# FFN of an adaLN block: 79 page blocks in three phases in place of 94 expert blocks in two

## The diff under test

Each expert has one region of rows in a single buffer, sixteen full pages of 128 rows and one to spare, filled over all four batches. The FFN has 79 blocks in three phases of 17, 16 and 46, for the pages that are full after two batches, after three, and the rest. A table that VectorE works out and TensorE lays along one row (`plan`, `take_table`) gives expert and page of each block; SyncE loads the page number and the place of the gate pair into registers for its two transfers. The open pages are filled up with blank rows by sixteen transfers before the last phase; the blank rows for surplus blocks are written earlier. Weights and b1 come in one copy, with three and four buffers. `down` adds b2 through a one-hot matrix. ScalarE scales the results. The router work of the last batch is spread over blocks 3 to 22, blocks 0 and 1 start within the last attention steps, the first half is added up in blocks 71 to 78, and GpSimd adds up the last three tiles.

```diff
+PHASES = [17, 16, 46]
+FROM = [0, 17, 33]
+BLOCKS = sum(PHASES)
+FIRST_HALF = FROM[2] + 47 - PHASES[0]
...
-XT, YR, GR = 8, 32, 4
+XT, YR, GR, W1R, W2R = 16, 32, 4, 3, 4
...
+TAIL = {2: ("n", UNITS - 1), 4: ("wo", B - 1, 1), 6: ("table", 1), 11: ("ln2", B - 1), 13: ("logit", B - 1),
+        16: ("count", B - 1), 21: ("table", 2)}
+SENDS = {B - 2: [n for n in range(2 * HP + 1)], B - 1: [0, 1, 2, 3, 4, 6, 7, 9, 10, 12, 13, 15, 16, 16, 16, 16, 18]}
+SENDS_LATER = [2, 8, 10, 12, 16]
+GIVEN_FIRST = 6
+ADD_UP = 71
+BY_POOL = 3
...
         y_all = vo[1][:, :, :, :].rearrange("p g i d -> p (g i d)")
         y_sb = [y_all[:, n * E:(n + 1) * E] for n in range(YR)]
         ot_all = ot[:, :, :].rearrange("p n s -> p (n s)")
-        qk_all = qk[:, :, :, :].rearrange("p u m s -> p (u m s)")
...
             def load_tile(J):
-                g, j = divmod(J, TILES)
-                if j == 0:
-                    sp.wait_ge(scattered[g], 16 * 2 * QT * TOPK)
...
+                for phase in range(3):
+                    if J == FROM[phase]:
+                        sp.wait_ge(owner_ready, 3 * phase + 3)
+                        for b in ((0, 1), (2,), (3,))[phase]:
+                            sp.wait_ge(scattered[b], 16 * QT * TOPK)
+                if J == FROM[2]:
+                    sp.wait_ge(filled, 16 * NX)
+                    sp.wait_ge(cleared, 16 * 8)
                 if J >= XT:
                     sp.wait_ge(up_mm, J - XT + 1)
-                part = xg[g][j * 128:(j + 1) * 128, :]
-                sp.dma_start_transpose(out=xt[J % XT], in_=part[:, 0:E].bitcast(f16)).then_inc(ld_xt[J % XT], 16)
-                if J >= XT:
-                    sp.wait_ge(meta_here, J - XT + 1)
-                sp.dma_start(meta[J % XT].bitcast(u32), part[:, E:ROW // 2]).then_inc(ld_meta[J % XT], 16)
...
+                page = sp.value_load(owner[0:1, 1, J:J + 1], min_val=0, max_val=NX * (PAGES + 1) + PHASES[2] - 1)
+                sp.dma_start_transpose(out=xt[J % XT], in_=xg_pages[ds(page, 1), :, 0:E].squeeze(0).bitcast(f16)).then_inc(ld_xt[J % XT], 16)
+                pair_at = sp.value_load(owner[0:1, 2, J:J + 1], min_val=E // 2, max_val=E // 2 + NX - 1)
+                sp.dma_start(back[:, J, :], xg_pages[ds(page, 1), :, :].squeeze(0).rearrange("p (c two) -> p c two", two=2)[:, ds(pair_at, 1), :].squeeze(1)).then_inc(ld_xt[J % XT], 16)
...
+            def fill(e):
+                row = sp.value_load(fill_at[0:1, e:e + 1], min_val=0, max_val=NX * REGION - 128)
+                sp.dma_start(xg[ds(row, 128), :], blank).then_inc(filled, 16)
...
-            for J in range(GROUPS * TILES):
+            for J in range(BLOCKS):
+                if J == FROM[2]:
+                    sp.wait_ge(fill_ready, 1)
+                    for e in range(NX):
+                        fill(e)
                 load_tile(J)
...
-                if J == ADD_UP - 2:
-                    sp.wait_ge(mid_free, JOB_DONE[("wo", B - 1, 1)])
-                    for n in range(2 * QT):
-                        load_rows(0, n)
+            sp.wait_ge(mid_free, JOB_DONE[("wo", B - 1, 1)])
+            for n in range(2 * QT):
+                load_rows(0, n)
...
+            def down(J):
+                if J >= 2:
+                    pe.wait_ge(y_ev, J - 1)
+                else:
+                    pe.wait_ge((pt_a, pt_b)[J], (STEPS, copies_by_dve(STEPS))[J])
+                if J in FROM:
+                    pe.wait_ge(mid_free, JOB_DONE[("table", FROM.index(J))])
+                if J == 0:
+                    pe.wait_ge(b2_here, 16)
+                pe.wait_ge(gelu_done, J * FT + FT)
+                dst = bank[2 + J % 2][:, 0:E]
+                mm(dst, hot[:, J:J + 1].broadcast_to([2 * NX, 128]), b2_rows, start=True, stop=False)
+                for f in range(FT):
+                    cols = slice(f * 128, (f + 1) * 128)
...
+                elif i == 3:
+                    up(1)
...
+                if g == STEPS + 2:
+                    up(0)
+            for J in range(2, BLOCKS + FLAG):
                 if J in TAIL:
                     job_on_pe(TAIL[J])
-                if J >= FLAG:
-                    down(J - FLAG)
+                if J < BLOCKS:
+                    up(J)
+                down(J - FLAG)
...
+            def output_rows(J):
+                act.wait_ge(down_mm, J + 1)
+                act.wait_ge(ld_xt[J % XT], 32 * (J // XT + 1))
+                if J >= YR:
+                    act.wait_ge(given[J % YR], 16 * (J // YR))
+                elif J == 0:
+                    act.wait_ge(pv_mm, UNITS)
+                A(y_sb[J % YR], bank[2 + J % 2][:, 0:E], ACT.Copy, scale=gate_of[:, J, 1:2]).then_inc(y_ev, 1)
...
+            for J in range(BLOCKS + FLAG):
                 if J in TAIL:
                     job_on_act(TAIL[J])
-                if J == 8:
+                if J < BLOCKS:
+                    gelu(J)
+                if J >= FLAG:
+                    output_rows(J - FLAG)
...
+            def slots_of(b, part):
                 each = [128, QT, TOPK, NX]
                 if part == 0:
-                    step(v.tensor_tensor(rank[:, n, :, :], rank[:, n, :, :],
-                                         first_row[:, :].unsqueeze(1).broadcast_to([128, QT, NX]), ALU.add))
-                    step(v.tensor_tensor(onehot[:, n, :, :, :], onehot[:, n, :, :, :],
-                                         rank[:, n, :, :].unsqueeze(2).broadcast_to(each), ALU.mult))
+                    step(v.tensor_tensor(onehot[:, :, :, :], onehot[:, :, :, :],
+                                         rank[:, :, :].unsqueeze(2).broadcast_to(each), ALU.mult))
                 else:
-                    step(v.tensor_reduce(slot_f[:, :, :], onehot[:, n, :, :, :], axis=AX.X, op=ALU.add))
-                    v.tensor_copy(slot[:, 2 * g + n, :, :], slot_f[:, :, :]).then_inc(slots_ready, 1)
+                    step(v.tensor_reduce(slot_f[:, :, :], onehot[:, :, :, :], axis=AX.X, op=ALU.add))
+                    v.tensor_copy(slot[:, b, :, :], slot_f[:, :, :]).then_inc(slots_ready, 1)
...
+            def plan(phase, part):
+                wide = 2 * NX if phase == 2 else NX
+                page_at = num[:, 2 * NX:3 * NX]
+                place = num[:, 5 * NX + QT * TOPK:5 * NX + QT * TOPK + 1]
+                if part == 0:
+                    if phase == 0:
+                        whole(pages[:, 0:NX], count[:, 1, :], -63.5)
+                        whole(ceil_half[:, :], count[:, 1, :], 63.5)
+                    elif phase == 1:
+                        whole(pages[:, 0:NX], count[:, 2, :], -63.5)
+                        step(v.tensor_tensor(pages[:, 0:NX], pages[:, 0:NX], done_by[:, 0, :], ALU.subtract))
+                    else:
+                        whole(pages[:, NX:2 * NX], count[:, B - 1, :], 63.5)
+                        step(v.tensor_tensor(ceil_half[:, :], ceil_half[:, :], done_by[:, 1, :], ALU.max))
+                        step(v.tensor_tensor(pages[:, NX:2 * NX], pages[:, NX:2 * NX], ceil_half[:, :], ALU.subtract))
+                        step(v.tensor_tensor(pages[:, 0:NX], ceil_half[:, :], done_by[:, 1, :], ALU.subtract))
+                elif part == 1:
+                    step(v.tensor_tensor_scan(upto[:, 0:wide], ones[:, 0:wide], pages[:, 0:wide], 0.0, ALU.mult, ALU.add))
+                    step(v.tensor_tensor(first[:, 0:wide], upto[:, 0:wide], pages[:, 0:wide], ALU.subtract))
+                    step(v.tensor_tensor(base[:, 0:NX], page_at, first[:, 0:NX], ALU.subtract))
+                    if phase:
+                        step(v.tensor_tensor(base[:, 0:NX], base[:, 0:NX], done_by[:, phase - 1, :], ALU.add))
+                    if phase == 2:
+                        step(v.tensor_tensor(base[:, NX:2 * NX], page_at, first[:, NX:2 * NX], ALU.subtract))
+                        step(v.tensor_tensor(base[:, NX:2 * NX], base[:, NX:2 * NX], ceil_half[:, :], ALU.add))
+                    step(v.tensor_scalar(base[:, wide:wide + 1], upto[:, wide - 1:wide], -1.0, float(NX * (PAGES + 1)), ALU.mult, ALU.add))
+                    if phase < 2:
+                        step(v.tensor_scalar(first[:, 0:NX], first[:, 0:NX], -1.0, float(PHASES[phase]), ALU.mult, ALU.add))
+                        step(v.scalar_tensor_tensor(done_by[:, phase, :], first[:, 0:NX], 0.0, pages[:, 0:NX], ALU.max, ALU.min))
+                    if phase == 1:
+                        step(v.tensor_tensor(done_by[:, 1, :], done_by[:, 1, :], done_by[:, 0, :], ALU.add))
+                elif part == 2:
+                    step(v.tensor_scalar(grid[:, 0:wide], upto[:, 0:wide], place, None, ALU.is_le))
+                    step(v.tensor_tensor(first[:, 0:wide], base[:, 1:wide + 1], base[:, 0:wide], ALU.subtract))
+                    step(v.tensor_tensor(first[:, 0:wide], first[:, 0:wide], grid[:, 0:wide], ALU.mult))
+                    step(v.reduce_sum(found[:, 1:2], first[:, 0:wide], AX.X))
```

(241 more changed lines are left out.)

287 lines of the change are left out of this document (96 added, 191 removed).

## The program it belongs to

```python
x = L0_attn_x                                  # (4, 512, 128)
h = _layernorm(x) * (1 + ca) + sa
x = x + ga * attention(h)                      # 16 heads of 64, causal, rotary
h = _layernorm(x) * (1 + cb) + sb
logits = -sum((h[:, :, None, :] - keys) ** 2, -1) + einsum('bld,ed->ble', h, rw) + rb   # 16 experts
topv, topi = top_k(logits, 4)
w = softmax(topv)
hidden = gelu(einsum('bld,efd->blef', h, w1) + b1, approximate=False)      # 512 wide
exp_out = einsum('blef,edf->bled', hidden, w2) + b2
x = x + gb * sum(w[..., None] * take_along_axis(exp_out, topi[..., None], 2), 2)
```

## Where the time went without the edit

| | |
|---|---|
| median of 3 runs | 723.81 us (721.9 to 725.76) |
| the profiled execution | 720.06 us |
| its span in the trace | 718.2 us |
| TensorE busy | 619.2 us (86%) |
| VectorE busy | 503.7 us (70%) |
| GpSimd busy | 400.2 us (56%) |
| ScalarE busy | 392.8 us (55%) |
| mean granted TensorE clock | 0.952 |

### One profiled run, no edit

How to read it: one execution, slowest core, us unless ns; L and a number is a source line. 1 busy time by engine, 2 the same in 40 slices (tenths; PEclk the granted TensorE clock), 3 DMA queues, 4 the chain that set the end, 5 groups by cost and what they waited for, 6 DMA issues and landing times. The chain is left out here.

```text
span 718.2 us, 15967 instructions
## 1 busy us (share of the span) xinstructions
PE 619.2 (86%) x5142; PEld 419.5 (58%) x5142; DVE 503.7 (70%) x1377; ACT 392.8 (55%) x1180; POOL 400.2 (56%) x417
## 2 busy tenths in 40 slices
PE   4689999999999999999998999578699999997760
PEld 3245565565465565464464574467588888886650
DVE  4576876858567958568978677366767777777746
ACT  4276666657646757646666756324355555553420
POOL 0766454666533666543568887235277777773330
PEclk9699999999999999999999999799699999999995
DMA  7127342453321311111222221112145343373214
GB/s 246 45 82 152 96 133 82 123 118 111 102 67 67 100 45 60 60 59 46 74 73 75 78 87 55 48 33 58 28 99 101 93 95 90 91 198 68 69 37 147
DMA packets 95080, 62.70 MB, mean 87 GB/s; under 512 B 59940, under 2 KB 77492, under 8 KB 94870
## 3 DMA queue, kind: packets, MB, share of 16 engines
q1 hardware_dynamic: 88918, 50.27, 25.3%
q0 software_dynamic: 6080, 11.41, 5.3%
HBM read 20.08 MB, written 20.16 MB: 56 GB/s over the span
## 5 line engine op out<-in xcount | busy, mean ns | idle before, releaser
L726 ACT ACTIVATE p_sb<-pair,row_max 128x128 f32<-128x128 f32 (+3 forms) x256 | 132.6, 527 | 55.8 <-DVE row_max L921 55.4
L921 DVE TENSOR_REDUCE row_max<-pair 128x2 f32<-128x256 f32 (+3 forms) x128 | 104.9, 819 | 46.3 <-PE pair L580 45.4
L1275 POOL TENSOR_TENSOR raw<-raw,rope 128x512 f32<-128x512 f32 x64 | 88.3, 1380 | 84.3 <-DMA rot_s<-raw 84.1
L1337 POOL DMA_INDIRECT yk<-vo,row_now x94 | 94.7, 1007 | 55.6 <-DVE vo L1176 28.1
L1280 POOL TENSOR_TENSOR qk<-raw,rot_s 128x512 f32<-128x512 f32 x64 | 82.9, 1295 | 76.4 <-PE pair L580 57.0
L577 PE MATMUL pair<-qk 64*128 64x384 f32 (+3 forms) x512 | 106.1, 492 | 5.2 <-DVE vo L897 4.0
L431 PE MATMUL pair<-vo,p_sb 128*128 128x128 f16 x376 | 72.0, 227 | 37.2 <-DVE pt_all L1210 35.4
L592 PE MATMUL turned<-ident,p_sb 128*128 128x128 f32 x640 | 95.6, 280 | 9.1 <-ACT pt_all L735 5.4
L592 PEld LDWEIGHTS turned<-ident,p_sb 128*128 128x128 f32 x640 | 72.0, 142 | 32.6 <-ACT p_sb L726 15.2
L805 ACT ACTIVATE rot_s<-pair,b_now 128x128 f32<-128x128 f32 x184 | 52.5, 367 | 66.0 <-PE pair L433 65.9
L805 ACT ACTIVATE raw<-pair,b_now 128x128 f32<-128x128 f32 x192 | 54.7, 367 | 56.3 <-PE pair L433 54.7
(11 more groups left out here) (195 smaller groups left out, 1185.3 us busy)
## 6 DMA issues: line engine op xcount, KB each, us to landing
rot_s<-raw SPq DMA_DIRECT2D x128, 128.0 KB, 2.0
xg<-fw SPq DMA_DIRECT2D x14, 384.0 KB, 3.9
stage<-in_w SPq DMA_DIRECT2D x16, 256.0 KB, 3.2
fw<-in_w SPq DMA_DIRECT2D x16, 256.0 KB, 3.2
ot<-yk SPq DMA_DIRECT2D x8, 256.0 KB, 3.7
qk<-yk SPq DMA_DIRECT2D x8, 256.0 KB, 4.9
xg<-in_spare SPq DMA_DIRECT2D x2, 752.0 KB, 7.6
vo<-xg SPq DMA_TRANSPOSE x94
```

Source lines behind the costliest of these rows:

```text
L726: A(p_sb[i][a][:, 0:n], pair[i % 2][:, a, 0:n], ACT.Exp, bias=row_max[u % 2][:, k:k + 1], scale=-1.0, accum_out=row_sum[u % 2][:, k:k + 1] ...
L921: v.tensor_reduce(row_max[u % 2][:, 2 * i:2 * i + 2], pair[i % 2][:, :, 0:(i + 1) * 128], axis=AX.X, op=ALU.min).then_inc(maxed, 1)
L1275: g.tensor_tensor(raw[m][:, :], raw[m][:, :], rope[:, 0, :], ALU.mult).then_inc(cos_done, 1)
L1337: g.indirect_dma_start(out=yk[group], out_offset=bass.IndirectOffsetOnAxis(ap=row_now[:, J % YR:J % YR + 1], axis=0), in_=y_sb[J % YR], in ...
```

## A guess before measuring

The prediction took TensorE to set the pace behind the attention, with blocks 1.96 us apart. Savings of 29 + 7 + 6 + 3 = 45 us from 723.8 gave 679 us, range 658 to 702.

## Timing with the edit

The kernel now needs 7.2% more time.

The changed kernel takes 775.68 us (median of 4 runs, 772.65 to 778.29), the kernel before 722.86 us (720.38 to 725.76): a ratio of 1.072, 95% interval 1.068 to 1.077. It is 53 us slower, with 15 blocks fewer. The profiled execution took 772.65 us, with a span of 770.8 us.

The account below looks back on a forecast made before the run.

Parts of the forecast that it names:

- likeliest case: Whole kernel: savings of 29, 7, 6 and 3 us, 45 in all, give 679 us; faster by over 0.5% had chance 0.93.
- rival: Last phase's 46 tiles: at 2.5 us each SyncE sets the pace, 25 us more before hiding, about 695; no separate chance.
- strongest way to slower: Last phase: SyncE at 4 us a tile adds 94 us, about 770, some 740 after hiding; slower had chance 0.04.
- sixteen fills: Ahead of the last phase: SyncE issues them as well, named among what works against the gain, without a size of their own.
- The sums of the first half: Eight sums make two blocks each last 5.58 us, not 3.92, 13 us in all; about half, 7 us, comes back.
- largest term: Stage behind the attention: dropping 15 of 94 blocks at 1.96 us each saves 29 us, all on the path.
- spread router work: Last batch's router chain, 500 to 520 us: about 12 us are lost; in pieces half, 6 us, comes back.
- three tiles on GpSimd: Final sums: three move to GpSimd, at 1.04 us for the reduction alone, saving 3 us.

## Review

### Why the prediction was wrong

The main cause of the slowdown is the time that SyncE spends on each tile. The changed kernel loads the page and the place of the gate pair into registers for each tile, and SyncE's queue then needs 3.1 us a tile where the block needs 1.9 on TensorE. With these addresses as constants and nothing else changed the kernel took 699.4 us instead of 775.7, 3.4% below the kernel before instead of 7.2% above it.

- **The likeliest case left SyncE out.** The prediction summed what TensorE and VectorE would save, 45 us, and put the two register loads of a tile into a rival, at 2.5 us a tile and 695 us. That step failed: it had seen that SyncE stood at 1.83 us against a block of 1.96, so that any 0.13 us more would make SyncE the pace, and yet gave no term for two loads. They and the addresses cost 1.26 us a tile: 0.46 for each load and 0.34 for the addresses, since with the loads kept and the addresses constant a tile took 2.76 us and with neither 1.84.
- **The rival was too small as well.** It charged 25 us for the 46 tiles of the last phase and took some 9 back for what the buffers hide. But the queue was behind from the 18th tile on, for 62 tiles, as the second phase too has to wait for its scatter (its first tile was loaded at 495.46 us) and begins with nothing loaded ahead, and the buffers hid next to nothing: 1.18 us more on the mean for each of 62 tiles (3.14 us against 1.96 with the addresses constant) are, as an estimate, 73 us, and 76.3 were measured.
- **That 4 us a tile gave nearly the right time is luck.** The prediction's strongest way to slower was about 770 us, 740 after hiding. The measured 775.7 us lie near the first figure, but at 3.1 us a tile, over 62 tiles, and with the costs of the fills and of the sums, for which it had no term.
- **The fills got no price.** The prediction named sixteen fills ahead of the last phase. They took 20.5 us of the queue, and TensorE waited 24.0 us there. With constants for the tiles alone the fills still took 20.8 us and the wait 17.4; constants for them as well brought the time from 699.4 to 688.3 us, the fills to 10.8 us and the wait to 4.2.
- **The sums of the first half.** The prediction expected 7 of the 13 us back that these cost before. It did not see that SyncE now asks for their rows behind its last tile. VectorE stood 26.4 us at the first sum and held back the weights of the following block. With the sums behind the last block and the rest unchanged the kernel took 758.8 us in a single run, 16.9 less; with all of SyncE's addresses constant, 673.5 against 688.3 us, 14.8 less. With the sums in the blocks and SyncE's addresses constant VectorE still stood 16.0 us at the first sum, so the order of the requests costs this without slow loads. Asking for the rows earlier, with the sums left in the blocks, was not run.
- **The savings came to their sum, though not term by term.** With SyncE's addresses constant and the sums last the kernel took 673.5 us, 49 us below the kernel before, where the prediction had added up 45 and forecast 679. Its largest term, fifteen blocks of 1.96 us, fits the blocks of 1.92 us that the constants leave, with the scaling on ScalarE. That the total fits so well is in part luck. The sums give nothing back there: from the end of the last `down` to the end of the execution 35.2 us pass, against 21.1 in the kernel before, since the sums now stand in that time. And the first `down` starts at 460.4 us in place of 470.8, a gain that had no term. What the spread router work and the three tiles on GpSimd gave was not measured by itself.

Added up: 76.3 us by the tiles' registers, 11.1 by the fills' and 14.8 by the place of the sums are 102 us, which turn a gain of 49 into a loss of 53. The three were taken away one on top of the other, so each number holds in that order; taken alone, the place of the sums was worth 16.9, by a single run.

### What to carry to other kernels

A queue that only issues transfers counts as an engine: where its time per tile is near the block's, as here, every register load and every computed address in it goes straight onto the path, and no busy share shows it. Price such an addition first, and if it can't be priced, let it decide the likeliest case and not only the tail. Where a transfer's result is waited for in the middle of a loop, look where in its queue the request stands: if it stands behind the loads of later blocks, and the queue has no lead over the loop, an early use of the data becomes a stop of the whole loop.

### What the runs showed of the hardware

A register loaded from the on-chip table cost SyncE's queue 0.46 us net (a tile took 2.76 us with two loads and 1.84 with none), and the addresses of two transfers made from registers 0.34 us a tile (3.10 against 2.76). The plain transfer behind a transposed one lasted 0.57 us where it followed at once and 0.35 behind a gap; the kernel before, which loads no register there, shows the same (0.58 us at 466.18 us, 0.33 at 473.67, behind a wait). A fill of 128 rows cost 1.28 us with its row in a register (20.47 / 16) and 0.68 us with a constant (10.83 / 16), a difference of 0.60 us for one load and one address together.

The Trainium skill, page "Runtime: NRT & Kernel Launch", section "Instruction fetch mechanics", gives some 200 ns a register for the loads that the runtime puts in; these are loads from device memory, and no run here shows one. The 0.46 us measured for a kernel's own load on SyncE, from the on-chip table, are over twice that, and for such a load the measurement decides.

A stop cost more than its length here: the eight `down` matmuls of the first block behind the gap at the fills spanned 2.00 us instead of 1.10, in the chain of the changed kernel; the windows below it have the granted clock as the last but two number.

```profile
550.14 23.43 issue
575.21 2.00 PE turned L668 x8
581.27 1.10 PE turned L668 x8
```

```profile
567.00:575.00 8.00, 1.44 (x13) 1.27 (x13) 0.00 (x0) 0.00 (x0) 0.00 (x0) 0.50 0.13 27
575.00:578.00 3.00, 3.00 (x19) 2.82 (x20) 0.43 (x1) 1.51 (x5) 0.00 (x0) 0.50 0.16 28
580.00:585.00 5.00, 3.55 (x39) 3.07 (x39) 1.71 (x4) 2.42 (x9) 2.13 (x2) 1.00 0.20 45
```

The granted clock was at the lower level of 1.2 GHz (0.50) towards the end of the stop and in the first 3 us of work behind it, and at 2.4 GHz (1.00) from 580 us on. It also fell without a long stop: among the late tiles the block at 613.09 us spanned 1.88 us, with the clock at 0.65 from 612 to 616 us, though TensorE had not waited longer than 1.9 us at once since 580 us; from 605 to 612 us TensorE had been busy 4.15 of 7 us at 1.00. The blocks at 650.89 and 688.56 us, of 2.00 us each, show the same (clock 0.59 over 650 to 654 us and 0.57 over 688 to 692).
